# All forty strips and eight convolutions of a deformable convolution in one TensorE loop of eight rounds

## The edit

TensorE's loop now has eight rounds of five strips and holds all forty strips and all eight convolutions. What its first and last round do beyond the strips is unused work, with handshakes on the other engines that match it: two projections of a zeroed `o2` for a window -1, the offsets of a window 9, and positions for the strips 40, 41 and half of 42. The positions of strip 1 and the first half of strip 2 now come ahead of the first fill. The last convolution is no longer split into columns before and after the last eviction. SyncE loads the last residual rows when the offsets of window 9 have been made, where it waited for those of window 8 and the seventh convolution before.

```diff
-        AHEAD = 3
         BLOCK = 256
-        ROUNDS = WINDOWS - 1
 
         SIDE_ORDER = [("off", 0), ("off", 1)]
         for w in range(WINDOWS):
-            if w < LAST:
-                SIDE_ORDER.append(("off", w + 2))
-            SIDE_ORDER += [("conv", w), ("h", w, 0), ("h", w, 1)]
+            SIDE_ORDER += [("h", w - 1, 0), ("h", w - 1, 1), ("off", w + 2), ("conv", w)]
+        SIDE_ORDER += [("h", LAST, 0), ("h", LAST, 1)]
...
-                sp.wait_ge(side_filled, side_number("off", LAST))
-                sp.sem_inc(shifted_next, SHIFT_LOADS)
-                for n, after in enumerate((side_number("off", LAST + 1), side_number("off", LAST + 1), side_number("conv", LAST - 1))):
-                    sp.wait_ge(side_filled, after)
+                for w in (LAST, LAST + 1):
+                    sp.wait_ge(side_filled, side_number("off", w))
+                    sp.sem_inc(shifted_next, SHIFT_LOADS)
+                    if w == LAST:
+                        sp.wait_ge(px_filled, 2 * STRIPS * LAST + 1)
+                        sp.sem_inc(near_loaded, ROW_LOADS)
+                sp.wait_ge(side_filled, side_number("off", LAST + 2))
+                for n in range((SEGS - EARLY_SEGS) // RES_SEGS):
                     load_residual(late, RES_SEGS * n, EARLY_SEGS)
...
+                nc.gpsimd.memset(o2[:, :], 0.0).then_inc(cleared, 1)
...
+                def px_unused(u, half):
+
+                    act.wait_ge(px_filled, 2 * u + half + 1)
                     act.sem_inc(px_free, 1)
...
+                    elif i in (0, 1):
+                        act.wait_ge(side_filled, side_number("h", -1, i))
+                        act.sem_inc(side_drained, 1)
...
-                    done = STRIPS * windows + STRIPS - 2
-                    return ((tilt_made, 4 * units), (diff_made, units), (evicted, PAIRS * (units - 1)), (px_free, 2 * units + 3), (near_loaded, ROW_LOADS * (windows + 1)),
-                            (far_loaded, ROW_LOADS * (windows + 1)), (shifted_next, SHIFT_LOADS * windows), (side_drained, side_number("off", 1) - 1 + 4 * windows))
+                    return ((tilt_made, 4 * (units + 1)), (diff_made, units), (evicted, PAIRS * units), (px_free, 2 * (units + 2)), (near_loaded, ROW_LOADS * (windows + 1)),
+                            (far_loaded, ROW_LOADS * windows), (shifted_next, SHIFT_LOADS * windows), (side_drained, side_number("off", 1) - 1 + 4 * windows))
...
-                def convolve(w, rows_of, lo=0, hi=W):
-
-                    for r in rows_of:
+                def convolve():
+
+                    for r in range(WROWS):
                         for kx in range(K):
                             for g in range(QUARTERS):
-                                mm = nc.tensor.matmul(ps_side[IC * g:IC * g + IC, r * W + lo:r * W + hi], wrot[:, r, kx, :], samples[:, g, K * r + kx, lo:hi],
+                                mm = nc.tensor.matmul(ps_side[IC * g:IC * g + IC, r * W:(r + 1) * W], wrot[:, r, kx, :], samples[:, g, K * r + kx, :],
                                                       start=(kx == 0), stop=(kx == K - 1))
...
+                positions_y(1)
+                positions_x(2, 0)
 
                 def sample(u):
 
                     fill(u)
-                    if u == 0:
-                        positions_y(1)
-                        positions_x(2, 0)
-                    if u + 2 < UNITS:
-                        positions_x(u + 2, 1)
+                    positions_x(u + 2, 1)
 
                 def between(u):
 
                     w, i = strip_of(u)
-                    if w and i in (0, 1):
+                    if i in (0, 1):
                         project(w - 1, i)
-                    if u + 2 < UNITS:
-                        positions_y(u + 2)
-                    if i == 3 and w < LAST:
+                    positions_y(u + 2)
+                    if i == 3:
                         offsets(w + 2)
-                    if i == STRIPS - 1 and w < LAST:
+                    if i == STRIPS - 1:
                         need(evicted, PAIRS * (u + 1))
                         need(side_drained, side_number("conv", w) - 1)
-                        convolve(w, range(WROWS)).then_inc(side_filled, 1)
-                    if u + 3 < UNITS:
-                        positions_x(u + 3, 0)
-
-                for u in range(AHEAD - 1):
-                    sample(u)
-                    between(u)
-                sample(AHEAD - 1)
-                pay(AHEAD, 0)
+                        convolve().then_inc(side_filled, 1)
+                    positions_x(u + 3, 0)
+
+                pay(0, 0)
                 pe.addr_align(BLOCK, max_nops=0)
-                with pe.Fori(0, ROUNDS):
-                    for u in range(AHEAD, AHEAD + STRIPS):
-                        between(u - 1)
+                with pe.Fori(0, WINDOWS):
+                    for u in range(STRIPS):
                         sample(u)
-                    pay(AHEAD + STRIPS, 1)
-                for s, total in totals(AHEAD + STRIPS * ROUNDS, ROUNDS):
+                        between(u)
+                    pay(STRIPS, 1)
+                for s, total in totals(UNITS, WINDOWS):
                     spent[s.name] = total
-                for u in range(AHEAD + STRIPS * ROUNDS, UNITS):
-                    between(u - 1)
-                    sample(u)
-                between(UNITS - 1)
-                own = STRIPS - 1
-                need(side_drained, side_number("conv", LAST) - 1)
-                convolve(LAST, range(WROWS), 0, FIRST_X[own])
-                need(evicted, PAIRS * UNITS)
-                convolve(LAST, range(WROWS), FIRST_X[own], W).then_inc(side_filled, 1)
                 project(LAST, 0, ps_side)
-                need(px_free, 2 * UNITS)
+                need(px_free, 2 * (UNITS + 2) + 1)
                 project(LAST, 1, ps_px)
...
+                    if u + 2 == UNITS:
+                        dve.wait_ge(py_filled, 2 * (UNITS + 1))
+                        dve.sem_inc(tilt_made, 4)
+                    if i == 3 and w >= LAST - 1:
+                        dve.wait_ge(side_filled, side_number("off", w + 2))
```

More of the change, by code:

```diff
@@ L908, in px_read @@
                     act.wait_ge(dist_made, 2 * u + half + 1)
+                    act.sem_inc(px_free, 1)
+                def px_unused(u, half):
+                    act.wait_ge(px_filled, 2 * u + half + 1)
                     act.sem_inc(px_free, 1)
@@ L949, in _ @@
                         distance(u + 2, 1)
+                    else:
+                        px_unused(u + 2, 1)
                     if i < STRIPS - 1:
@@ L960, in _ @@
                         px_read(u + 3, 0)
+                    else:
+                        px_unused(u + 3, 0)
                 keep(LAST, 0)
@@ L1067, in _ @@
                 offsets(0)
-                pe.wait_ge(cleared, QUARTERS)
+                pe.wait_ge(cleared, QUARTERS + 1)
                 keep_awake(AWAKE[0])
@@ L1220, in _ @@
                         turn(u + STRIPS)
+                    if u + 2 == UNITS:
[3 more added lines that the diff above has]
+                        dve.wait_ge(side_filled, side_number("off", w + 2))
+                        dve.sem_inc(side_drained, 1)
                     if i == 3 and w == LAST - 1:
-                        dve.wait_ge(side_filled, side_number("off", LAST + 1))
-                        dve.sem_inc(side_drained, 1)
                         dve.wait_ge(parts_ready, WINDOWS)
@@ L1233, in _ @@
                 dve.wait_ge(flag_ready, 1)
+                dve.wait_ge(py_filled, 2 * (UNITS + 2))
                 statistics(dve)
```

## What the kernel has to compute

```python
# before this: four rounds of patch attention on the last 32x32 patch of x
xd = relu(group_norm(conv1x1(x, w1), g1, b1))          # 128 -> 32 channels, 128x128 pixels
offset1 = conv3x3(xd, w_off)                            # 18 offsets: (dy, dx) of 9 taps
# deform_conv(xd, offset1, w_def): every tap is sampled bilinearly at
py = gy + ky + dy;  px = gx + kx + dx                   # four corners, weights from py, px
out1 = einsum("bckhw,ock->bohw", sampled, w_def)
out = out1 + xd
out = relu(group_norm(conv1x1(out, w3), g3, b3)) + x    # 32 -> 128 channels
```

## Baseline

| | |
|---|---|
| time, median of 3 runs | 406.47 us (403.25 to 407.31) |
| the profiled execution's own time | 408.8 us |
| its span, slowest core (core 4) | 407.1 us |
| spans of the other cores | 400.3 to 405.6 us |
| TensorE matmul busy | 324.1 us (80%) |
| VectorE busy | 238.7 us (59%) |
| ScalarE busy | 199.4 us (49%) |
| first fill of `phase2` starts | 157.68 us |
| last projection starts | 378.82 us |

### One profiled run, no edit

How to read it: one execution, slowest core, us unless ns; L and a number is a source line. 1 busy time by engine, 2 the same in 40 slices (tenths; PEclk the granted TensorE clock), 3 DMA queues, 4 the chain that set the end, 5 groups by cost and what they waited for, 6 DMA issues and landing times.

```text
span 407.1 us, 18042 instructions; the slowest of 8 cores (400.3 to 407.1 us)
## 1 busy us (share of the span) xinstructions
PE 324.1 (80%) x8120; PEld 193.1 (47%) x8120; DVE 238.7 (59%) x521; ACT 199.4 (49%) x344; POOL 36.4 (9%) x61
## 2 busy tenths in 40 slices
PE   0598889899789897789899899898998989978200
PEld 0153344444255454547556556565565645657100
DVE  1247666664685545638656768596685974640580
ACT  1132414233205106664855966859768597661370
POOL 5000000000001030011001111111011111000000
PEclk9999999778888677668878889999999999985855
DMA  7999999999901423123123033231330013500085
GB/s 203 308 331 328 327 332 323 331 323 319 298 17 44 103 57 82 49 62 81 44 66 95 17 96 74 60 83 36 93 77 14 0 36 73 116 2 5 0 229 188
DMA packets 29896, 54.17 MB, mean 133 GB/s; under 512 B 13392, under 2 KB 15952, under 8 KB 29728
## 3 DMA queue, kind: packets, MB, share of 16 engines
q1 hardware_dynamic: 29328, 53.07, 44.3%
q10 hardware_dynamic: 432, 0.37, 0.4%
q0 software_dynamic: 96, 0.20, 0.2%
HBM read 40.71 MB, written 5.96 MB: 115 GB/s over the span
## 4 chain that ended last, share of the span: by engine, by line
PE 48%; DMA 13%; ACT 12%; DVE 11%; issue 11%; SPq 1%; ACTq 0%; DVEq 0%
PE ps_taps L1041 17%; DMA xr<-in_x 12%; PE ps_side L1050 7%; PE ps_y L400 5%; ACT dist L904 5%; PE ps_side L998 4%; DVE hats L1180 4%; ACT hats L916 3%; PE ps_l L419 3%; PE ps_taps L1064 3%; ACT samples L923 2%; PE ps_px L1009 2%; DVE hh L1495 2%; SPq L130 1%; PE ps_l L466 1%
## 5 line engine op out<-in xcount | busy, mean ns | idle before, releaser
L1180 DVE SCALAR_TENSOR_TENSOR hats<-ps_py,hats 128x504 f32<-128x504 f32 (+1 forms) x160 | 90.8, 629 | 69.6 <-ACT hats L916 65.1
L1041 PE MATMUL ps_taps<-hats,xt 32*32 32x84 f32 (+5 forms) x5760 | 101.2, 330 | 7.7 <-ACT samples L923 5.9
L1041 PEld LDWEIGHTS ps_taps<-hats,xt 32*32 32x32 f32 x5760 | 87.1, 108 | 24.0 <-issue 17.3
L923 ACT ACTIVATE samples<-ps_taps 128x672 f32<-128x672 f32 (+1 forms) x80 | 53.7, 683 | 49.0 <-PE ps_taps L1041 48.7
L904 ACT ACTIVATE dist<-ps_px,neg 128x504 f32<-128x504 f32 (+1 forms) x80 | 51.5, 644 | 37.9 <-PE ps_px L1009 35.4
L916 ACT ACTIVATE hats<-dist,one 128x504 f32<-128x504 f32 (+1 forms) x80 | 50.3, 683 | 1.6 <-ACT dist L904 1.2
L889 POOL TENSOR_TENSOR xt<-xt 128x224 f32<-128x224 f32 x40 | 28.3, 713 | 190.6 <-DVE xt L1140 177.8
L400 PE MATMUL ps_y<-xr,w_in 128*32 128x480 f32 x256 | 35.0, 625 | 3.0 <-DMA xr<-in_x 2.9
L1009 PE MATMUL ps_px<-rows,selb 32*128 32x504 bf16 (+1 forms) x80 | 30.7, 384 | 4.5 <-ACTq L909 3.8
L1050 PE MATMUL ps_side<-samples,wrot 128*32 128x128 f32 (+2 forms) x864 | 26.6, 286 | 5.9 <-DVE far L1143 3.9
L998 PE MATMUL ps_side<-shared,woffk 96*32 96x512 f32 x216 | 28.8, 670 | 1.4 <-DMA shared<-xd 1.4
(11 more groups left out here) (191 smaller groups left out, 333.3 us busy)
## 6 DMA issues: line engine op xcount, KB each, us to landing
xr<-in_x SPq DMA_DIRECT2D x16, 1920.0 KB, 29.2
shared<-xd SPq DMA_DIRECT2D x93, 66.0 KB, 2.0
out<-hh SPq DMA_DIRECT2D x14, 256.0 KB, 4.1
xres<-in_xown SPq DMA_DIRECT2D x10, 256.0 KB, 4.1
offset_rows<-parts SPq DMA_DIRECT2D x32, 54.0 KB
others<-in_patches SPq DMA_DIRECT2D x1, 1536.0 KB, 12.5
shared<-in_xown SPq DMA_DIRECT2D x6, 256.0 KB, 4.2
rows<-offset_rows SPq DMA_DIRECT2D x32, 35.4 KB
```

What stands on the lines that cost most here:

```text
L923: nc.scalar.activation(samples[:, 2 * pair:2 * pair + 2, :, first:first + p], ps_s[:, 2 * pair:2 * pair + 2, 0:WROWS * K * p].rearrange("p ...
L1041: mm = nc.tensor.matmul(ps_s[IC * j:IC * j + IC, g, lo * p:(hi + 1) * p], xt[own, row, t, part], taps[n][own, 2 * lo + r + 1:2 * hi + r + ...
L1180: nc.vector.scalar_tensor_tensor(hats_of(u)[:, m, own], ps_py[:, half, 0:n], 0.0, hats_of(u)[:, 0, own], towards, ALU.mult).then_inc(tilt_ ...
```

## A guess before measuring

Behind the start-up, TensorE was taken to bound the deformable stage. The stage's end at 3.8 us less and its start at 0.5 us more gave 3.3 us less: 403.0 us, between 400.0 and 406.0.

## Measured

Change in run time: +1.7%.

| | before | after |
|---|---|---|
| time, median of 10 runs each | 405.87 us | 410.81 us |
| range | 400.37 to 409.62 us | 408.59 to 413.72 us |
| ratio to before, 95% interval | | 1.0174 [1.0099, 1.0248] |
| the profiled execution's own time | 408.8 us | 407.76 us |
| its span, slowest core | 407.1 us (core 4) | 405.1 us (core 1) |

The kernel became 1.7% slower, with an interval from 1.0% to 2.5%. The medians differ by 4.9 us, or 1.2%; the ratio differs from theirs because it leaves out runs of either kernel that were disturbed. Measured again later, on chip 8 and with 12 runs of it, the ratio was 1.0093 [1.0045, 1.0142]: 412.56 against 409.73 us. The profiled execution of the kernel after was shorter than any of the ten timed runs, so the two traces can't be subtracted as wholes; they are read stage by stage.

What follows compares the result with a forecast made beforehand.

Steps and rivals of the forecast that it cites:

- The sum is 3.3 us less: Whole kernel: 3.8 us less at the end of the deformable stage and 0.5 us more at its start.
- The loop's pace and clock hold through the eighth round: End of the deformable stage: strip 38's fill to the last convolution takes 11.4 us, not 15.2 us; 3.8 us less.
- The unused offsets fill the gap: Last round: unused offsets occupy the gap where TensorE now idles, so pace and clock hold; reason given for 3.8 us less.
- The start is 0.5 us more: Stage start: two added projections of 1.08 us each, mostly in TensorE's waiting time; first fill about 1 us later, VectorE earlier.
- The strongest way to the other side: Late residual loads, beginning near 368 us, delay the first addition of x; with eighth-round clock at 0.50, about 409 us.

## Review

### Why the prediction was wrong

**The main cause of the slowdown.** Each round of TensorE's loop ends with eight instructions that lower semaphores, and then the branch. Before, this stood behind the third strip's fill, where TensorE had to wait 1.30 us for VectorE anyway. The change moved it between the convolution and the next round's first fill, where TensorE waits for nobody: the gap ahead of that fill grew from 0.31 to 0.83 us, and a round at full clock from 25.4 or 25.7 us to 26.0 or 26.3 us. Seven such gaps of 0.52 us make 3.6 us. With six of the eight semaphore instructions moved ahead of the convolution, where TensorE waits 0.96 us for another engine, and the branch left in its place, the gap was 0.31 us again and the kernel took 407.51 us, 0.9944 of before, against 412.56 us (1.0093) for the changed kernel on the same chip: 5.1 us. Without this cost the change would have been a small gain, or none that can be told from noise (the interval of 0.9944 is [0.9882, 1.0007]). With the end of the round put back behind the third strip's fill, so that strips 0 to 2, 38 and 39 were straight code again while the unused work stayed, the kernel took 1.0014 [0.9977, 1.0052] of before.

**"The sum is 3.3 us less": the missing term.** The prediction put the end of the stage at 3.8 us less and its start at 0.5 us more, and the round ends at nothing. It counted an eighth round as if it cost only its work, took the loop's pace from a round whose end stood elsewhere, and expected that pace to hold. It never asked where in the round the end of the loop would now lie. That step failed: the round ends cost 7 * 0.52 = 3.6 us. With them the sum would have been about zero, 0.3 us more instead of 3.3 us less.

**"The loop's pace and clock hold through the eighth round": right in its mechanism, less in the measured gain.** The stretch from the fill of strip 38 to the end of the last convolution was put at 11.4 us; it took 11.4 us on a core with full clock and 12.7 us on one where that fill ran slower (3.46 us in place of 2.37). The gain was put at 3.8 us, from one core, whose 15.2 us were above the median of the eight (14.4 us). In the medians that stretch became shorter by 2.3 us in the first measurement (14.4 to 12.0) and by 3.2 us on chip 8 (14.6 to 11.4). The time from the seventh convolution to the last projection but one, with one of the new round ends inside, fell by 1.8 us (32.0 to 30.2) and by 2.7 us (32.2 to 29.5).

**"The unused offsets fill the gap" as the reason: at most a part.** The prediction put the slow end down to a low clock and to a last convolution in 192 instructions instead of 96. With the unused offsets and the whole convolution in straight code the end still took 32.2 us, at a clock of 1.00 for the core read, with stalls of 0.97 and 1.16 us on TensorE's own instructions. The kernel before had such stalls too, of 1.70 and 0.55 us on a core of its second trace. Straight code behind the loop has to be brought in as it runs; in the loop it is there already. The Trainium skill ("Runtime: NRT & Kernel Launch", Instruction fetch mechanics) says that the next block of instructions is fetched while the current one runs and that crossing into it is "mostly hidden". Here it wasn't: straight fills of 144 matmuls and 144 weight loads stood still for 1 to 2 us at a time.

**"The start is 0.5 us more": about right.** The first fill came about 2 us later, not 1 us, and the first convolution at the same time within 0.4 us in the medians (5.0 + 28.8 = 33.8 us before, 7.1 + 26.6 = 33.7 us after; 33.3 and 33.7 us on chip 8). The cores of one trace differ there by several us, so the size of this term isn't settled. With the whole first round as straight code and without the unused projections the first convolution came no sooner (34.2 us), and the kernel took 416.83 us, because the loop's first pass had to be brought in later (33.5 us for that round against 28.0).

**The strongest way to the other side wasn't it.** It was that late residual loads would hold back the first addition of x, with a clock of 0.50 in the last round. The stretch behind the last projection but one took 28 to 29.6 us in both kernels, and the last round ran mostly at a clock of 1.00.

**A low clock isn't the reason.** The granted clock differs between the cores of one execution, and the kernel after could have been unlucky. In the runs on chip 8 that the ratios compare, the cores with a mean granted clock of 0.86 to 0.90 had a median span of 404.7 us before, 407.5 us after and 402.3 us with the six semaphore instructions moved; the cores at 0.91 or more had 399.5, 402.3 and 397.5 us. So at a like clock the change costs 2.8 us and moving the six instructions brings 4.8 to 5.2 us.

**What stays open.** On chip 8 the ratio makes the loss 409.73 * 0.0093 = 3.8 us. The round ends (+3.6), the end (about -2.7 - 0.5 = -3.2 without its own round end) and the start (+0.4) give +0.8 us. Another 0.6 us lie outside the cores' spans: the launch took 1.9 us more than its slowest core's span before and 2.5 us after, in the medians of the same runs; what takes them wasn't looked into. The remaining 2.4 us have no shown place. The second convolution came 1.1 us later on chip 8, of which a round end is 0.5, and 0.8 us sooner in the first measurement; the stage's first position came 4.1 us later on chip 8 and 2.4 us sooner in the first measurement, with one trace of each kernel. That moving six instructions brought 5.1 us, more than the 3.6 us counted, isn't explained either; the intervals are 2 to 3 us wide to either side. In the first measurement the ratio's interval begins at 1.0099, so at least 4 us were lost there, and about 2 us of them stay open.

### What to carry to other kernels

The end of a loop on an engine's sequencer has a price in every round, and it is free only where the engine would wait anyway; before a loop is rotated or enlarged, look in the timeline at what the engine does on both sides of the new seam. Bookkeeping of semaphores doesn't have to stand at the seam: put each lowering where its last wait is behind and the next stall still ahead. Take the gain at a stage's end from all cores and not from the slowest core of one execution.

### What the runs showed of the hardware that was not expected

- Eight semaphore instructions and a branch between two matmuls left TensorE idle for 0.45 us; two of them and the branch left it idle for none. The Trainium skill ("Advanced Engine Details and Errata", Control Flow Timing) has branches at about 51 and 108 ns. The second trace agrees in so far as two semaphore instructions and the branch fit into the 0.31 us between the starts of a position and the next fill; it gives no time of the branch by itself.
- A loop body of 1,736 TensorE instructions moved 17 instruction packets; one of 3,472 moved 69, its fills waited 28.2 us for their instructions between 200 and 380 us, and the kernel took 462.81 us, 1.13 of before.
- Straight code as a first round made the loop's first pass slower: 33.5 us for that round against 28.0 for the same round of the changed kernel, with a single stall of 2.14 us on the core read.
